# A graph network's edge counts: three buckets' digits summed in one number, in nine column blocks

## The chip, the core and the metric

The kernel runs on one core of a Trainium2 chip. The metric is the device time of one execution in microseconds (us), the median of several runs. TensorE, VectorE (DVE), ScalarE (ACT) and GpSimd (POOL) work in parallel, each on its own list of instructions, and SyncE (SP) starts most transfers; they wait for one another by semaphores. Each engine has a sequencer that handles the instructions in order: it computes registers, takes branches, waits, and hands the rest to the engine.

## The reference, cut to what matters

A graph of 3125 nodes and 103125 edges (sorted by destination) goes through four layers: two SAGE sums with means, four GCN convolutions, an equivariant convolution with edge weights, and two GAT attentions, each layer with a residual and a layer norm. Six of the sums over edges have no weight on an edge beyond what can be put on the nodes:

```python
def _segment_sum(src, seg, n):
    return jax.ops.segment_sum(src, seg, n)
agg = jax.ops.segment_sum(h[src] * coef[:, None], dst, num_segments=x.shape[0])
```

For these six it is enough to know how many edges go from node s to node d. The kernel counts that once, as a matrix of 3200 x 3200 small integers, and each of the six sums is then a product with that matrix. The count is what the change is about.

## The kernel before

The nodes are padded to NP = 3200, that is 25 buckets (BUCKETS) of P = 128. The edges are cut into 806 tiles of 128; a tile whose edges belong to two buckets of destinations is taken once for each. This makes 830 items, padded to ITEMS_RUN = 832 = 52 turns (TURNS) of 16 (RING). An item is a pair (tile, bucket). Which bucket and which tile an item has is computed at run time (L1149 to L1163), stored by SP to memory (`item_d`, L325 to L328) and loaded back as rows: `bk_row` holds the bucket of each item (L329), `first_tiles` the tile (L330). TensorE waits for both rows at L668.

The edge count runs in this way. For each item VectorE writes two matrices of zeros and ones in bf16: `src_hot` (L1187), 128 edges by 3200 nodes, with a one where the edge's source is, by comparing a row of node numbers (`node_iota16`, centred about MID so that f16 holds them) with the source column `src_f`; and `dst_hot` (L1189), 128 edges by 128 places in the bucket, by comparing `iota` with `dloc`. There are four copies of each (CRING), so VectorE can be up to four items ahead; it waits for `count_done` (L1186). TensorE (`count_edges`, L613 to L628) reads the item's bucket from `bk_row` into a register (L620), waits until ScalarE has emptied the accumulator of the bucket before (`count_zeroed`, L622) and VectorE has written the item (`count_ready`, L623), and then multiplies each of the 25 blocks of 128 columns of `src_hot` with `dst_hot`, adding into its own 128 of 3200 columns of the accumulator `acc`, 7 of PSUM's 8 banks (L625). Items come in the order of their buckets, about 33 in a row for each. When the last item of a bucket is done, ScalarE (L951 to L965) copies the 3200 columns to `counts` in fp8 (L958), zeroes the accumulator (L961), and sums what exceeds MOST = 15 into `over` (L964); up to 15, fp8 holds a count exactly. TensorE may not touch the next bucket before the accumulator is zero. At the end VectorE adds up `over` (L1193), TensorE adds over the partitions (L671), and a flag (L1195) is set if any count was above 15; then all six sums take another way, by gathers (`gather_pass`), which doesn't run here.

Ahead of the count, on the path to it: GpSimd gathers the destinations and sources of the items' tiles (L461, L462, recorded at L451), VectorE casts them (L1168 to L1170), TensorE transposes them (L664), and VectorE copies the results (L1175 to L1177) and casts the row of node numbers to f16 (L1180). Behind the count: the first sum begins with transposes (L539) and the products with the counts (L634).

Two more places are used for comparison. `weighted_pass` (L590 to L611), later in the kernel, adds products into a place of the accumulator that depends on the item's bucket: where four items share a bucket, the place is computed once (L605); where they don't, each reads its bucket from `bk_row` (L610) and computes its place (L611); both record their matmul at L598. And `copy_w` (L1029) is a group of four ScalarE instructions whose scale is at a column computed from a register, k x 16 + 4 x j.

Of the kernel before, what the change touches and what calls it, by code (L numbers as in the profile page):

```python
# [26 lines left out]
I32 = mybir.dt.int32  # L27
BF16 = mybir.dt.bfloat16
F16 = mybir.dt.float16
F8 = mybir.dt.float8e4  # L30
ALU = mybir.AluOpType
ACT = mybir.ActivationFunctionType
AX = mybir.AxisListType.X

P = 128
# [32 lines left out]
QUADS = RING // GROUP  # L68
CRING = 4
MOST = 15  # L70
CSPLIT = NP // 2
PASSES = 6
# [8 lines left out]
def gnn_kernel(nc, io, out):  # L81
    with ExitStack() as ctx:
# [60 lines left out]
        small = sb("small", [P, 48])  # L143
        over = gat[:, 0:BUCKETS + 1]

# [4 lines left out]
        item_f, thresh = rows[:, 0:8 * IBLK], rows[:, P:P + BUCKETS]  # L150
        item_i = sb("item_i", [P, 2 * IBLK], I32)
        thresh_i = sb("thresh_i", [P, BUCKETS - 1], I32)
# [5 lines left out]
        rp_d = dram("rp_d", [NP + P])  # L158
        item_d = dram("item_d", [2, IPAD], I32)
        alt_tab = dram("alt_tab", [NP, D])  # L160
# [18 lines left out]

        src_hot = mem[:, 2 * SLOT:2 * SLOT + CRING * CSPLIT].bitcast(BF16)  # L180
        dst_hot = hot[:, 0:CRING * P // 2].bitcast(BF16)
        node_iota = G[5]
        node_iota16 = G[4][:, 0:CSPLIT].bitcast(F16)
        src_f = G[4][:, CSPLIT:CSPLIT + IPAD]
        over_junk = G[5][:, 0:CSPLIT].bitcast(BF16)
        tw_ring = big[:, SLOT:SLOT + 2 * ZR * P]
        tw_act, tw_th = big[:, SLOT + 2 * ZR * P:SLOT + 3 * ZR * P], G[6][:, 0:ZR * P]
# [113 lines left out]
        def _(sp):  # L301
# [22 lines left out]
            sp.wait_ge(S("items_ready"), 1)  # L324
            for r in range(2):  # L325
                sp.dma_start(item_d[r].rearrange("(c p) -> p c", p=P),
                             item_i[:, r * IBLK:(r + 1) * IBLK]).then_inc(S("item_out"), 16)
            sp.wait_ge(S("item_out"), 32)  # L328
            load(bk_row[:], item_d[0:1, 0:ITEMS_RUN], "item_in")  # L329
            load(first_tiles, item_d[1:2, 0:ITEMS_RUN], "item_in")  # L330

# [35 lines left out]
            load(tile_row, item_d[1:2, :], "item_in")  # L367
            sp.wait_ge(S("item_in"), 48)

# [69 lines left out]
        def _(pool):  # L439
# [6 lines left out]

            pool.iota(node_iota, [[1, NP]], base=-MID, channel_multiplier=0,
                      allow_small_or_imprecise_dtypes=True).then_inc(S("node_iota"), 1)
# [79 lines left out]
        def _(pe):  # L528
# [138 lines left out]
            pe.wait_ge(S("itemsT_used"), 1)  # L667
            pe.wait_ge(S("item_in"), 32)  # L668
            count_edges()
            pe.wait_ge(S("over"), 1)  # L670
            pe.matmul(side[:, 0:1], ones[:, 0:P], over[:, BUCKETS:BUCKETS + 1], start=True, stop=True).then_inc(S("over_ps"), 1)  # L671
            alt = alt_flag(pe)
# [255 lines left out]
        def _(act):  # L928
# [19 lines left out]

            act.sem_inc(S("count_zeroed"), 1)
            act.wait_ge(S("items_ready"), 1)  # L950
            for b in range(BUCKETS):  # L951
                if b < BUCKETS - 1:
                    last_item = act.value_load(thresh_i[0:1, b:b + 1], min_val=0, max_val=ITEMS)
                    hold(act, S("count_done"), last_item + (CRING + 1))
                else:
                    act.wait_ge(S("count_done"), ITEMS_RUN + CRING)
                column = counts[:, :, b * P:(b + 1) * P]
                nc.scalar.activation(column, acc.rearrange("p (s d) -> p s d", d=P), ACT.Copy,  # L958
                                     saturate=True).then_inc(S("count_copied"), 1)
                act.wait_ge(S("count_copied"), b + 1)  # L960
                nc.scalar.activation(acc, acc, ACT.Copy, scale=0.0).then_inc(S("count_zeroed"), 1)  # L961
                if b:
                    act.wait_ge(S("over_seen"), b)
                nc.scalar.activation(over_junk.rearrange("p (s d) -> p s d", d=P), column, ACT.Relu, bias=small[:, 1:2],  # L964
                                     accum_out=over[:, b:b + 1]).then_inc(S("over_seen"), 1)  # L965
            alt = alt_flag(act)
# [124 lines left out]
        def _(dve):  # L1091
# [83 lines left out]
            vec.tensor_copy(dloc[:], ps[:, 0:IPAD])  # L1175
            vec.tensor_scalar(src_f, ps[:, 1024:1024 + IPAD], float(MID), None, ALU.subtract)
# [15 lines left out]
            dve.wait_ge(S("over_seen"), BUCKETS)  # L1192
            vec.tensor_reduce(over[:, BUCKETS:BUCKETS + 1], over[:, 0:BUCKETS], AX, ALU.add).then_inc(S("over"), 1)  # L1193
# [8 lines left out]

            dve.wait_ge(S("item_in"), 32)

# [578 lines left out]
```

## Time and profile before

| what | time |
|---|---|
| median of 3 runs | 8094.21 us (8087.93 to 8097.89) |
| span of the profiled execution | 8095.8 us |
| edge count, first matmul to the last | 1386.4 us |

In the profile PE is TensorE's matmuls, PEld its weight loads, PEldq the instructions that TensorE's sequencer handles itself (registers, branches, waits), DVEq, ACTq and SPq the same of other engines. Busy time leaves such instructions out. "issue" is idle time in which an engine waited for nothing that the profile shows. The granted clock of TensorE is a share of 2.4 GHz; 0.5 is the lower of its two levels, 1.2 GHz. A matmul's own duration (216 to 219 ns here) includes its way through the array; matmuls overlap, so the distance of their starts is what they cost.

### The profile page before, as it was taken

The page shows a single profiled execution, that of the slowest core. Times are in us where ns is not written, and L with a number is a line of the kernel's source. Part 1 is how long each engine was busy: PE and PEld are TensorE (multiplying, and loading weights), DVE is VectorE, ACT ScalarE, POOL GpSimd, SP SyncE. Part 2 cuts the span into 40 slices and gives each one's busy share as a digit, 9 for nine tenths or more (in the row PEclk, how much of TensorE's full clock was granted, in tenths as well). Part 3 has the DMA queues.
Part 4 walks back from the last instruction along what each step waited for, and adds up shares of the span by engine and source line. Part 5 has one row for each costly group of instructions (what it writes and reads, how often), then busy time and mean ns, then how long its engine had stood idle before and what let it go on. Part 6 is the DMA issues. An engine that isn't in the chain of part 4 may idle for free.

```text
span 8095.8 us, 118614 instructions
## 1 busy us (share of the span) xinstructions
PE 4856.9 (60%) x37222; PEld 3742.7 (46%) x37223; DVE 3603.7 (45%) x6641; ACT 1056.7 (13%) x1909; POOL 3760.8 (46%) x3805
## 2 busy tenths in 40 slices
PE   2889898898977777765776660344443550344443
PEld 2888888644535555542444430233333440333332
DVE  4777777412136666656111114222223783222225
ACT  0111111100113333322222220000000110000001
POOL 1000000000017777740777773677775563777773
PEclk9999999999989989987777765555555665555555
DMA  3000000000011111110000001211111001111111
GB/s 45 0 0 0 0 0 0 0 9 1 1 41 51 50 50 50 51 34 15 7 3 3 3 3 58 59 50 50 50 50 37 10 2 51 48 50 50 50 50 30
DMA packets 181241, 224.32 MB, mean 28 GB/s; under 512 B 114621, under 2 KB 135997, under 8 KB 179114
## 3 DMA queue, kind: packets, MB, share of 16 engines
q0 software_dynamic: 122512, 174.57, 9.2%
q1 hardware_dynamic: 58650, 48.65, 2.1%
q8 instruction: 55, 0.90, 0.0%
q14 instruction: 24, 0.20, 0.0%
HBM read 198.30 MB, written 24.65 MB: 28 GB/s over the span
## 4 chain that ended last, share of the span: by engine, by line
PE 31%; POOL 28%; issue 16%; DVE 11%; DMA 9%; ACT 3%; DVEq 2%; POOLq 0%; SPq 0%; ACTq 0%
POOL rings L451 25%; PE ps L625 14%; DMA rings<-tab,idx_ring 8%; PE ps L634 8%; PE ps L598 5%; DVE mem L1291 2%; DVE rings L1269 2%; PE ps L533 1%; POOL gat L451 1%; ACT mem L958 1%; ACT ps L961 1%; PE ps L559 1%; DVE mem L1497 1%; DVE idx_ring L1223 1%; POOL mem L451 1%
## 5 line engine op out<-in xcount | busy, mean ns | idle before, releaser
L451 POOL DMA_INDIRECT rings<-tab,idx_ring x2496 | 2517.1, 1008 | 896.5 <-issue 703.7
L598 PE MATMUL ps<-rings 128*128 128x128 f32 x3328 | 905.4, 446 | 1322.0 <-DVE rings L1269 1308.8
L598 PEld LDWEIGHTS ps<-rings 128*128 128x128 f32 x3328 | 750.2, 326 | 1477.2 <-issue 1477.2
L451 POOL DMA_INDIRECT rings<-asrc,idx_ring x1066 | 1012.1, 949 | 701.7 <-issue 322.7
L625 PE MATMUL ps<-rings,mem 128*128 128x128 bf16 x20800 | 1229.1, 224 | 157.8 <-ACT ps L961 142.6
L625 PEld LDWEIGHTS ps<-rings,mem 128*128 128x128 bf16 x20800 | 1215.6, 101 | 171.4 <-issue 153.1
L451 POOL DMA_INDIRECT mem<-in_ea_rows,item_i x7 | 6.6, 944 | 2220.1 <-DVEq L1334 2218.2
L1187 DVE TENSOR_SCALAR mem<-mem 128x3200 bf16<-128x3200 f16 x832 | 876.1, 1053 | 345.2 <-PE ps L625 239.8
L1269 DVE TENSOR_TENSOR rings<-rings,mem 128x512 f32<-128x512 f32 x416 | 289.7, 696 | 1098.8 <-DMA rings<-tab,idx_ring 1098.8
L758 PE MATMUL ps<-mem,rings 128*128 128x256 f32 x1664 | 470.2, 432 | 333.4 <-DVE mem L1392 224.4
L634 PE MATMUL ps<-mem 128*128 128x512 fp8e4 (+1 forms) x3150 | 616.9, 358 | 22.4 <-ACT mem L971 13.1
L758 PEld LDWEIGHTS ps<-mem,rings 128*128 128x128 f32 x1664 | 336.3, 213 | 410.1 <-issue 363.9
L814 PE MATMUL ps<-mem,weights 128*128 128x416 f32 x496 | 305.6, 708 | 294.3 <-DVE mem L1462 290.2
L634 PEld LDWEIGHTS ps<-mem 128*128 128x128 bf16 x3150 | 290.4, 98 | 340.0 <-issue 15.2
L1253 DVE TENSOR_TENSOR rings<-iota,dloc 128x512 f32<-128x512 f32 x624 | 429.4, 689 | 0.3 <-issue 0.3
L933 ACT ACTIVATE mem<-mem 128x512 f32<-128x512 f32 (+1 forms) x63 | 35.1, 580 | 2750.4 <-DVE mem L1286 2750.4
L814 PEld LDWEIGHTS ps<-mem,weights 128*128 128x128 f32 x496 | 116.5, 260 | 412.6 <-DVE mem L1462 342.4
L1223 DVE COPY idx_ring<-srcI 128x8 int32 (+1 forms) x312 | 61.4, 197 | 544.9 <-PE ps L598 544.3
L741 PEld LDWEIGHTS ps<-weights,mem 100*128 100x128 f32 x1664 | 226.8, 197 | 116.4 <-issue 116.2
L1367 DVE TENSOR_TENSOR mem<-rings,mem 128x384 f32<-128x384 f32 x208 | 116.6, 560 | 345.4 <-DMA rings<-tab,idx_ring 345.4
L807 PE MATMUL ps<-mem,rings 128*128 128x416 f32 x496 | 263.7, 641 | 9.8 <-DMA mem<-tw_d 9.8
L1588 DVE COPY mem<-rings 128x52 f32 (+1 forms) x62 | 12.5, 201 | 562.7 <-DMA rings<-asrc,idx_ring 562.7
(279 smaller groups left out, 5394.8 us busy)
## 6 DMA issues: line engine op xcount, KB each, us to landing
rings<-tab,idx_ring POOLq DMA_INDIRECT x2496
rings<-asrc,idx_ring POOLq DMA_INDIRECT x1066, 2.3
mem<-in_ea10T SPq DMA_DIRECT2D x832, 5.0 KB
run<-mem SPq DMA_DIRECT2D x4, 1612.0 KB, 5.2
mem<-seg_d SPq DMA_DIRECT2D x2, 3224.0 KB, 10.4
mem<-nodevec_d SPq DMA_DIRECT2D x3, 1600.0 KB, 6.9
tab<-mem SPq DMA_DIRECT2D x3, 1600.0 KB, 6.2
seg_d<-mem SPq DMA_DIRECT2D x1, 3224.0 KB, 9.1
```

What stands on the lines that cost most here:

```text
L451: pool.indirect_dma_start(dst, None, table, bass.IndirectOffsetOnAxis(index, 0)).then_inc(S(sem), 16)
L598: return pe.matmul(ps[:, bass.ds(place, P)], hot[:, u * P:(u + 1) * P], rows[:, u * P:(u + 1) * P], start=False, stop=False, skip_group_ch ...
L625: last = pe.matmul(ps[:, k * P:(k + 1) * P], src_hot[:, c * NP + k * P:c * NP + (k + 1) * P], dst_hot[:, c * P:(c + 1) * P], start=False, ...
L634: pe.matmul(ps[:, a:b], parts16[part][:, k * P:(k + 1) * P], counts[:, k, a:b], start=(part == 0 and k == 0), stop=False, skip_group_check ...
L741: last = pe.matmul(ps[:, (2 + g % 2) * 512 + j * P:(2 + g % 2) * 512 + (j + 1) * P], hid_ring[:, ((g % 2) * GROUP + j) * P:((g % 2) * GROU ...
L758: last = pe.matmul(ps[:, o:o + 256], hot[:, u * P:(u + 1) * P], msg_ring[:, m:m + 256], start=(j == 0 or not together), stop=(j == GROUP - ...
L807: pe.matmul(ps[:, (q % 2) * 512:(q % 2) * 512 + TW_COLS], taln, tw_ring[:, a:a + TW_COLS], start=True, stop=True).then_inc(S("tw1"), 1)
L814: pe.matmul(ps[:, (2 + q % 2) * 512:(2 + q % 2) * 512 + TW_COLS], w["taw2"], tw_act[:, q * TW_COLS:(q + 1) * TW_COLS], start=True, stop=Tr ...
L1187: vec.tensor_scalar(src_hot[:, c * NP:(c + 1) * NP], node_iota16, src_f[:, bass.ds(i * RING + u, 1)], None, ALU.is_equal)
L1253: return vec.tensor_tensor(cut(hot[:, g * GROUP * P:(g + 1) * GROUP * P], P), iota[:].unsqueeze(1).to_broadcast([P, GROUP, P]), wide(dloc[ ...
L1269: vec.tensor_tensor(cut(group, C), cut(group, C), wide(pT[:, bass.ds(k * (4 * GROUP), 4 * GROUP)], C), ALU.mult).then_inc(S("item_ready"), 1)
L1291: link(vec.reciprocal(rstd[:, a:b], rstd[:, a:b]))
```

## The change

The count goes into fewer columns. The source nodes are cut into three ranges of 1152 (CW = 9 x 128). `src_hot` has 1152 columns in place of 3200 and compares with `src_col`, the source's place in its range; `dst_hot` carries a weight in place of a one: 1 for the first range, 256 for the second, 65536 for the third (`src_weight`). One number of the accumulator so holds three counts as bytes. TensorE makes 9 products for an item in place of 25. A bucket needs 1152 columns, so there are two accumulators of three banks, taken in turn by even and odd buckets. Which one an item takes is computed with the items (bucket and 1, times CSLOT = 1536), stored and loaded as a third row (`slot_row`), and read by TensorE into a second register for each item; the products go to `slot + k * P`. `count_zeroed` starts at 2 in place of 1.

ScalarE copies the 1152 columns as integers to `packed`, zeroes the accumulator, spreads the three bytes of each number with three instructions to `counts`, and makes two sums in place of one: all counts of a column, and what exceeds 15. The flag now also rises when the sum of all counts isn't the number of edges.

```diff
+CBLOCKS = 9
+CDIGITS = 3
+CBASE = 256
+CW = CBLOCKS * P
+CSLOT = 3 * 512
...
+        def packed_at(b):
+
+            return ps[:, (b % 2) * CSLOT:(b % 2) * CSLOT + CW]
...
-            for r in range(2):
+            for r in range(3):
...
             load(bk_row[:], item_d[0:1, 0:ITEMS_RUN], "item_in")
+            load(slot_row[:], item_d[2:3, 0:ITEMS_RUN], "item_in")
...
                         b = pe.value_load(bk_row[0:1, bass.ds(i * RING + u, 1)], min_val=0, max_val=BUCKETS - 1)
+                        slot = pe.value_load(slot_row[0:1, bass.ds(i * RING + u, 1)], min_val=0, max_val=CSLOT)
 
                         pe.wait_ge(S("count_zeroed"), b + 1)
                         pe.wait_ge(S("count_ready"), i * RING + (u + 1))
-                        for k in range(BUCKETS):
-                            last = pe.matmul(ps[:, k * P:(k + 1) * P], src_hot[:, c * NP + k * P:c * NP + (k + 1) * P],
+                        for k in range(CBLOCKS):
+                            last = pe.matmul(ps[:, bass.ds(slot + k * P, P)],
+                                             src_hot[:, c * CW + k * P:c * CW + (k + 1) * P],
...
-            act.sem_inc(S("count_zeroed"), 1)
+            act.sem_inc(S("count_zeroed"), 2)
             act.wait_ge(S("items_ready"), 1)
+
+            def unpack(b):
+
+                column = counts[:, :, b * P:(b + 1) * P]
+                digits = packed[b % 2].bitcast(U8).rearrange("p (k d four) -> p four k d", four=4, d=P)
+                for g in range(CDIGITS):
+                    k = min(CBLOCKS, BUCKETS - g * CBLOCKS)
+                    nc.scalar.activation(column[:, g * CBLOCKS:g * CBLOCKS + k, :], digits[:, g, 0:k, :], ACT.Copy,
+                                         saturate=True).then_inc(S("count_copied"), 1)
+                act.wait_ge(S("count_copied"), (CDIGITS + 1) * (b + 1))
+                if b:
+                    act.wait_ge(S("over_seen"), 2 * b)
+                junk = over_junk.rearrange("p (s d) -> p s d", d=P)
+                nc.scalar.activation(junk, column, ACT.Identity,
+                                     accum_out=over[:, BUCKETS + b:BUCKETS + b + 1]).then_inc(S("over_seen"), 1)
+                act.wait_ge(S("over_seen"), 2 * b + 1)
+                nc.scalar.activation(junk, column, ACT.Relu, bias=small[:, 1:2],
+                                     accum_out=over[:, b:b + 1]).then_inc(S("over_seen"), 1)
...
+                nc.scalar.copy(packed[b % 2], packed_at(b)).then_inc(S("count_copied"), 1)
+                act.wait_ge(S("count_copied"), (CDIGITS + 1) * b + 1)
+                nc.scalar.activation(packed_at(b), packed_at(b), ACT.Copy, scale=0.0).then_inc(S("count_zeroed"), 1)
+                unpack(b)
...
+            link(vec.tensor_scalar(item_i[:, 2 * IBLK:3 * IBLK], item_i[:, 0:IBLK], 1, None, ALU.bitwise_and))
+            link(vec.tensor_scalar(item_i[:, 2 * IBLK:3 * IBLK], item_i[:, 2 * IBLK:3 * IBLK], float(CSLOT), None, ALU.mult))
...
-            link(vec.tensor_copy(node_iota16, node_iota))
+            vec.tensor_copy(node_iota16, node_iota)
+            vec.tensor_scalar(src_col, src_f, float(CW), -float(CW), ALU.is_ge, ALU.mult)
+            link(vec.tensor_scalar(src_weight, src_f, float(CW), float(CBASE - 1), ALU.is_ge, ALU.mult))
+            link(vec.tensor_tensor(src_col, src_col, src_f, ALU.add))
+            link(vec.tensor_scalar(src_tmp, src_f, 2.0 * CW, -float(CW), ALU.is_ge, ALU.mult))
+            link(vec.tensor_tensor(src_col, src_col, src_tmp, ALU.add))
+            link(vec.tensor_scalar(src_tmp, src_f, 2.0 * CW, float(CBASE * CBASE - CBASE), ALU.is_ge, ALU.mult))
+            link(vec.scalar_tensor_tensor(src_weight, src_weight, 1.0, src_tmp, ALU.add, ALU.add))
...
-                    vec.tensor_scalar(src_hot[:, c * NP:(c + 1) * NP], node_iota16,
-                                      src_f[:, bass.ds(i * RING + u, 1)], None, ALU.is_equal)
-                    vec.tensor_scalar(dst_hot[:, c * P:(c + 1) * P], iota[:], dloc[:, bass.ds(i * RING + u, 1)], None,
-                                      ALU.is_equal).then_inc(S("count_ready"), 1)
...
+                    vec.tensor_scalar(src_hot[:, c * CW:(c + 1) * CW], node_iota16,
+                                      src_col[:, bass.ds(i * RING + u, 1)], None, ALU.is_equal)
+                    vec.tensor_scalar(dst_hot[:, c * P:(c + 1) * P], node_iota16[:, 0:P],
+                                      dloc[:, bass.ds(i * RING + u, 1)], src_weight[:, bass.ds(i * RING + u, 1)],
+                                      ALU.is_equal, ALU.mult).then_inc(S("count_ready"), 1)
...
+            vec.scalar_tensor_tensor(misfit, high_sum, float(OVER_WEIGHT), all_sum, ALU.mult,
+                                     ALU.subtract).then_inc(S("over"), 1)
...
-            vec.tensor_scalar(flag[:], side[0:1, 0:1], 0.0, None, ALU.is_gt).then_inc(S("flag"), 1)
+            vec.tensor_scalar(flag[:], side[0:1, 0:1], (-E + OVER_WEIGHT / 2) / P, None, ALU.is_gt).then_inc(S("flag"), 1)
```

## Rows read from the trace of the kernel before

**Rows 1.** The page: shares of the chain by line, and one costly group.
```profile
POOL rings L451 25%; PE ps L625 14%; DMA rings<-tab,idx_ring 8%; PE ps L634 8%; PE ps L598 5%; DVE mem L1291 2%; DVE rings L1269 2%; PE ps L533 1%; POOL gat L451 1%; ACT mem L958 1%; ACT ps L961 1%; PE ps L559 1%; DVE mem L1497 1%; DVE idx_ring L1223 1%; POOL mem L451 1%
...
L451 POOL DMA_INDIRECT rings<-tab,idx_ring x2496 | 2517.1, 1008 | 896.5 <-issue 703.7
```

**Rows 2.** Stretches: start:end length, busy us of PE PEld DVE ACT POOL, PEclk, DMA.
```profile
143.60:1530.00 1386.40, 1229.10 (x20800) 1215.58 (x20800) 1037.35 (x1662) 206.74 (x96) 0.00 (x0) 0.94 0.02 2
...
263.90:268.50 4.60, 4.56 (x48) 4.56 (x49) 1.25 (x2) 2.87 (x2) 0.00 (x0) 0.57 0.00 0
```

**Rows 3.** Chain in time (start, us, what), one turn; waits (us, times, longest).
```profile
284.35 21.12 PE ps L625 x375
305.79 0.78 issue
307.02 8.56 PE ps L625 x150
...
PE ps L625 <- ACT ps L961: 142.6, 24, 6.0
```

**Rows 4.** TensorE's sequencer in the count, L620 and L623 (xcount: ns min/median/max).
```profile
L620 PEldq FUSED_REGOPS  x1612: 37/146/165, 141.8 to 1527.9; - x180
L620 PEldq TENSOR_LOAD <-bk_row x832: 296/301/502, 141.2 to 1527.6; - x167
L620 PEldq SEQ_ASSERT  x832: 18/18/24, 142.0 to 1528.1; - x167
...
L623 PEldq ALU_OP  x832: 32/32/32, 142.2 to 1528.3; - x167
```

**Rows 5.** L598 in all; L610 and L598 in one mixed group; its weight loads.
```profile
L598 PEldq FUSED_REGOPS  x536: 46/46/60, 5133.6 to 7981.8; - x179
...
L610 PEldq FUSED_REGOPS  x8: 46/98/151, 5175.1 to 5178.3; - x8
L610 PEldq TENSOR_LOAD <-bk_row x4: 298/304/309, 5175.2 to 5177.9; - x4
...
L598 PEldq FUSED_REGOPS  x4: 60/60/60, 5175.9 to 5178.6; - x4
...
5175.99 0.50 PEld L598 LDWEIGHTS ps<-rings 128*128 128x128 f32 x2 [3.87 <-issue]
...
5178.69 0.50 PEld L598 LDWEIGHTS ps<-rings 128*128 128x128 f32 x2 [0.38 <-issue]
```

**Rows 6.** ScalarE's sequencer at L1029, four instructions at offsets from a register.
```profile
L1029 ACTq FUSED_REGOPS  x816: 46/46/80, 2419.3 to 3568.2; - x164
```

**Rows 7.** ScalarE behind the last bucket, in order of time (start, us).
```profile
1530.04 2.84 ACT L958 ACTIVATE mem<-ps 128x3200 fp8e4<-128x3200 f32 x1 [22.29 <-PE ps L625]
1532.91 2.82 ACT L961 ACTIVATE ps<-ps 128x3200 f32<-128x3200 f32 x1
1535.64 2.95 ACT L964 ACTIVATE mem<-mem,small 128x3200 bf16<-128x3200 fp8e4 x1
```

**Rows 8.** VectorE at the first items, in order of time.
```profile
143.30 0.28 DVE L1189 TENSOR_SCALAR rings<-iota,dloc 128x128 bf16<-128x128 f32 x1
143.49 1.05 DVE L1187 TENSOR_SCALAR mem<-mem 128x3200 bf16<-128x3200 f16 x1
...
144.46 0.28 DVE L1189 TENSOR_SCALAR rings<-iota,dloc 128x128 bf16<-128x128 f32 x1
```

**Rows 9.** The way to the first item, in order of time.
```profile
111.84 0.97 SPq L326 DMA_DIRECT2D item_d<-item_i  x2
...
123.48 0.29 SPq L303 DMA_DIRECT2D bk_row<-item_d  x1
...
131.25 0.63 DVE L1168 CAST mem<-mem 128x896 f32<-128x896 int32 x1 [19.17 <-DMA mem<-in_src_rows,item_i]
...
132.57 1.09 DVE L1170 TENSOR_TENSOR mem<-mem,rings 128x896 f32<-128x896 f32 x1
...
140.13 1.83 DVE L1180 CAST mem<-mem 128x3200 f16<-128x3200 f32 x1
```

More of the change, by code:

```diff
@@ L30 @@
 F8 = mybir.dt.float8e4
+U8 = mybir.dt.uint8
 ALU = mybir.AluOpType
@@ L69 @@
 CRING = 4
+CBLOCKS = 9
[3 more added lines that the diff above has]
+CSLOT = 3 * 512
+assert CW <= CSLOT and CBLOCKS * CDIGITS >= BUCKETS
 MOST = 15
+OVER_WEIGHT = 8
 CSPLIT = NP // 2
@@ L143, in gnn_kernel @@
         small = sb("small", [P, 48])
-        over = gat[:, 0:BUCKETS + 1]
+        over = gat[:, 0:2 * BUCKETS + 3]
         quad_tile = gat[0:1, 4 * BUCKETS:4 * BUCKETS + ITEMS_RUN // GROUP].bitcast(I32)
@@ L150, in gnn_kernel @@
         item_f, thresh = rows[:, 0:8 * IBLK], rows[:, P:P + BUCKETS]
-        item_i = sb("item_i", [P, 2 * IBLK], I32)
+        item_i = sb("item_i", [P, 3 * IBLK], I32)
         thresh_i = sb("thresh_i", [P, BUCKETS - 1], I32)
@@ L158, in gnn_kernel @@
         rp_d = dram("rp_d", [NP + P])
-        item_d = dram("item_d", [2, IPAD], I32)
+        item_d = dram("item_d", [3, IPAD], I32)
         alt_tab = dram("alt_tab", [NP, D])
@@ L178, in gnn_kernel @@
         assert 4 * SLOT + 3 * CSPLIT <= 7 * SLOT + 20 * RUN - COUNTS
-        src_hot = mem[:, 2 * SLOT:2 * SLOT + CRING * CSPLIT].bitcast(BF16)
+        src_hot = mem[:, 2 * SLOT:2 * SLOT + CRING * CW // 2].bitcast(BF16)
         dst_hot = hot[:, 0:CRING * P // 2].bitcast(BF16)
-        node_iota = G[5]
-        node_iota16 = G[4][:, 0:CSPLIT].bitcast(F16)
-        src_f = G[4][:, CSPLIT:CSPLIT + IPAD]
+        packed = [mem[:, 2 * SLOT + CRING * CW // 2 + i * CW:2 * SLOT + CRING * CW // 2 + (i + 1) * CW].bitcast(I32)
+                  for i in range(2)]
         over_junk = G[5][:, 0:CSPLIT].bitcast(BF16)
+        node_iota = G[5][:, 0:CW]
+        slot_row = G[5][0:1, CSPLIT:CSPLIT + ITEMS_RUN].bitcast(I32)
+        assert 5 * SLOT + CSPLIT + ITEMS_RUN <= 7 * SLOT + 20 * RUN - COUNTS
+        at_col = 5 * SLOT - 4 * IPAD - CW // 2
+        node_iota16 = mem[:, at_col:at_col + CW // 2].bitcast(F16)
+        src_f, src_col, src_weight, src_tmp = (mem[:, at_col + CW // 2 + i * IPAD:at_col + CW // 2 + (i + 1) * IPAD]
+                                               for i in range(4))
+        assert 2 * SLOT + CRING * CW // 2 + 2 * CW <= at_col
+        def packed_at(b):
+            return ps[:, (b % 2) * CSLOT:(b % 2) * CSLOT + CW]
         tw_ring = big[:, SLOT:SLOT + 2 * ZR * P]
@@ L367, in _ @@
             load(tile_row, item_d[1:2, :], "item_in")
-            sp.wait_ge(S("item_in"), 48)
+            sp.wait_ge(S("item_in"), 64)
             sp.wait_ge(S("scaled"), 1)
@@ L445, in _ @@
                       allow_small_or_imprecise_dtypes=True).then_inc(S("iotas"), 1)
-            pool.iota(node_iota, [[1, NP]], base=-MID, channel_multiplier=0,
+            pool.iota(node_iota, [[1, CW]], base=0, channel_multiplier=0,
                       allow_small_or_imprecise_dtypes=True).then_inc(S("node_iota"), 1)
@@ L667, in _ @@
             pe.wait_ge(S("itemsT_used"), 1)
-            pe.wait_ge(S("item_in"), 32)
+            pe.wait_ge(S("item_in"), 48)
             count_edges()
             pe.wait_ge(S("over"), 1)
-            pe.matmul(side[:, 0:1], ones[:, 0:P], over[:, BUCKETS:BUCKETS + 1], start=True, stop=True).then_inc(S("over_ps"), 1)
+            pe.matmul(side[:, 0:1], ones[:, 0:P], over[:, 2 * BUCKETS + 2:2 * BUCKETS + 3], start=True,
+                      stop=True).then_inc(S("over_ps"), 1)
             alt = alt_flag(pe)
@@ L956, in _ @@
                     act.wait_ge(S("count_done"), ITEMS_RUN + CRING)
[L957 to L965, printed above, removed]
+                nc.scalar.copy(packed[b % 2], packed_at(b)).then_inc(S("count_copied"), 1)
+                act.wait_ge(S("count_copied"), (CDIGITS + 1) * b + 1)
+                nc.scalar.activation(packed_at(b), packed_at(b), ACT.Copy, scale=0.0).then_inc(S("count_zeroed"), 1)
+                unpack(b)
             alt = alt_flag(act)
@@ L1175, in _ @@
             vec.tensor_copy(dloc[:], ps[:, 0:IPAD])
-            vec.tensor_scalar(src_f, ps[:, 1024:1024 + IPAD], float(MID), None, ALU.subtract)
+            vec.tensor_copy(src_f, ps[:, 1024:1024 + IPAD])
             vec.tensor_copy(srcI[:], ps[:, 1024:1024 + IPAD]).then_inc(S("itemsT_used"), 1)
@@ L1186, in _ @@
                     dve.wait_ge(S("count_done"), i * RING + (u + 1))
-                    vec.tensor_scalar(src_hot[:, c * NP:(c + 1) * NP], node_iota16,
-                                      src_f[:, bass.ds(i * RING + u, 1)], None, ALU.is_equal)
-                    vec.tensor_scalar(dst_hot[:, c * P:(c + 1) * P], iota[:], dloc[:, bass.ds(i * RING + u, 1)], None,
-                                      ALU.is_equal).then_inc(S("count_ready"), 1)
-            dve.wait_ge(S("over_seen"), BUCKETS)
-            vec.tensor_reduce(over[:, BUCKETS:BUCKETS + 1], over[:, 0:BUCKETS], AX, ALU.add).then_inc(S("over"), 1)
+                    vec.tensor_scalar(src_hot[:, c * CW:(c + 1) * CW], node_iota16,
[3 more added lines that the diff above has]
+                                      ALU.is_equal, ALU.mult).then_inc(S("count_ready"), 1)
+            dve.wait_ge(S("over_seen"), 2 * BUCKETS)
+            high_sum, all_sum, misfit = (over[:, 2 * BUCKETS + i:2 * BUCKETS + i + 1] for i in range(3))
+            link(vec.tensor_reduce(high_sum, over[:, 0:BUCKETS], AX, ALU.add))
+            link(vec.tensor_reduce(all_sum, over[:, BUCKETS:2 * BUCKETS], AX, ALU.add))
+            vec.scalar_tensor_tensor(misfit, high_sum, float(OVER_WEIGHT), all_sum, ALU.mult,
+                                     ALU.subtract).then_inc(S("over"), 1)
             dve.wait_ge(S("over_ps"), 1)
-            vec.tensor_scalar(flag[:], side[0:1, 0:1], 0.0, None, ALU.is_gt).then_inc(S("flag"), 1)
+            vec.tensor_scalar(flag[:], side[0:1, 0:1], (-E + OVER_WEIGHT / 2) / P, None, ALU.is_gt).then_inc(S("flag"), 1)
             alt = alt_flag(dve)
@@ L1201, in item_columns @@
                 dve.wait_ge(S(sem), n)
-            dve.wait_ge(S("item_in"), 32)
+            dve.wait_ge(S("item_in"), 48)
             buckets_f, same = rows[0:1, 0:ITEMS_RUN], hot[0:1, 0:ITEMS_RUN // GROUP]
```

2 lines of the change are left out of this document (1 added, 1 removed).

## The prediction

> **What bounds the kernel now.** I read the page first, for the shares and the chain of work that ended last [rows 1]: one stage stands out in the first slices, L625, with 14% of the whole chain, and it is the stage that the change rewrites. The reader is to see that no other stage is touched: the chain's gathers (L451) and sums (L634, L598) keep their code and their data. Second, the stretch view of the edge count [rows 2]: 1386.4 us, 20800 matmuls, TensorE busy 1229 us. Third, the chain in order of time [rows 3], which tells how the stage runs. A turn of 16 items shows 375 matmuls in 21.12 us, so (21.12 - 0.22)/374 = 55.9 ns for a pair of weight load and matmul, and 25 x 55.9 ns = 1.40 us for an item. Between turns stands 0.78 us of "issue", and at each of 24 bucket changes TensorE stands still for some 5.9 us (142.6 us in all), because the accumulator has to be copied and zeroed by ScalarE (L958, L961: 2.84 and 2.82 us [rows 7]) before the next bucket may start. 832 items x 1.40 = 1165 us; 24 changes with 142.6 us of standstill and 1.9 us each of a slower stretch behind it (below) = 188 us; 51 turn ends (a turn is 307.02 - 284.35 = 22.67 us, 16 items are 22.4) = some 14 us. That makes 1367 of the 1386 us; most of the rest is in the first turns.
>
> Fourth, and this decides, the instructions that TensorE's own sequencer handles before an item's matmuls [rows 4]. They don't count as busy and stand on no chain. For the one value that an item reads, the bucket number, there are per item an address computation of about 42 ns (37 to 46), a register load of 301 ns, a range computation of 146 ns and an assertion of 18 ns; then two computations of 32 ns for the waits (L623, and the same at L622). That is 571 ns of execution (0.95 us with the gaps below), and the sequencer does it in order, one after another. Today it is hidden: the 25 pairs of the item before take 1.40 us in the array meanwhile.
>
> What such a sequence costs with the gaps between its members is seen where TensorE is bound by it, in the weighted sums when four tiles have different buckets [rows 5]: the first weight loads of its four products at L598 start between 5175.99 and 5178.69, so a product takes 2.70/3 = 0.90 us, each time with 0.4 us of "issue" ahead of it. In each period stand five register instructions of 46, 304, 151, 18 and 60 ns, 579 ns in all; the rest, (900 - 579)/5 = 64 ns, is the gap behind each, with the dispatch of the loads and matmuls in it.
>
> **The change part by part.** TensorE, an item: 9 pairs instead of 25, 9 x 55.9 ns = 0.50 us of array time, a saving of 0.89 us. But the sequencer's part grows. (a) A second value is read, slot, from a row of its own: another address, load, range and assertion, 42 + 301 + 146 + 18 + 4 x 64 = 763 ns. Two reads are 1526 ns. (b) The two wait computations stay: 2 x (32 + 64) = 192 ns. (c) The output address was a constant and becomes slot + k x 128, another for each k. No row has this on TensorE nine times over, so I bound it. Where instructions differ by a constant in a register's offset, the trace has a register computation for each: ScalarE's L1029, four per group at k x 16 + 4 x j, has 816 of them for 832 activations, 46 ns each [rows 6]. On TensorE, a place that differs costs 60 ns [rows 5]. So nine times (46 to 60) + 64 ns, 0.99 to 1.12 us; I take 1.04. The bound from below is the group with one bucket, where four matmuls share a single computation (of 416 groups 40 are mixed, and 376 + 4 x 40 are the 536 computations of [rows 5]); that needs the same address, and here no two are the same.
>
> The sum for an item is 1.53 + 0.19 + 1.04 = 2.76 us of sequencer against 0.50 us of array: the sequencer becomes the bound, at twice the present 1.40 us. 832 x 2.76 = 2296 us. A turn end costs between the 0.3 us that it adds now and the 0.78 us of its "issue" [rows 3]; I take 0.5, as it has nothing to hide behind, 26 us. With some 5 us for the first turn the stage takes 2327 us, 940 us more than now.
>
> Other parts. The bucket change: with two accumulators and an item count of about 33 per bucket, the next bucket runs while ScalarE empties the last one, so the 188 us of the changes go; this is already in the sum, which has no such term. ScalarE's cover is a bucket's time of 33 x 2.76 = 91 us. Its work there, scaled by columns from 2.84, 2.82 and 2.95 us for 3200 [rows 7]: two steps at 1152 columns (1.1 us each), three unpackings (3.2 us together), two sums over 3200 (2.95 each), 11.3 us. Hidden even if the strided bytes read several times slower. VectorE, an item: 0.97 us start to start for the 3200 columns and 0.19 us for the 128 [rows 8]; at 1152 columns 0.35 (in proportion) to 0.45 us (a straight line through both), and the second step at most a little over 0.19. So 0.6 us, under 2.76 us. The ring of four keeps it three items ahead.
>
> Lower clock: at the stretch behind a standstill the granted clock is 0.57, that is mostly the lower level of 1.2 GHz, and 48 matmuls take 4.56 us, 95 ns each [rows 2]. With bursts of nine and idle between, TensorE may stay at that level; nine take 0.86 us then, still under 2.76 us. No cost.
>
> Start: the path to the first item runs over the 14 row gathers, VectorE and the transposes [rows 9]. Two more small steps before the gathers are 0.4 us. Behind the transposes the cast of 3200 columns (1.83 us) shrinks to 1152 (0.7 us), and seven steps over 896 columns come in: four with one source (0.63 us, as the casts at L1168) and three with two (1.09 us, as L1170), 5.8 us. Together 4.5 + 0.4 = 5 us later. SP stores a third row of items and loads it among the other two, whose loads it begins to issue at 123.5 us [rows 9]; TensorE asks for them behind the transposes, at 140 us, so 16 us of cover make the third free. Without it, it would cost between 0.5 us (an issue, half of 0.97) and 5.8 us (half of the 11.6 us from the first store to the first load). End: behind the last matmul ScalarE now has 11.3 us instead of 8.6 before the flag is known [rows 7], 3 us more.
>
> The Trainium skill has a rule against the new read: its page "DMA: Bandwidth & Descriptors", section "Latency and other measured facts", gives a tensor_load a floor of about 600 ns. By that page the new read would cost 0.3 us more, 832 x 0.3 = 250 us in all (an estimate). The trace doesn't agree: 832 such loads took 301 ns in the median [rows 4], and they are the same instruction from the same kind of row.
>
> Sum against the profiled execution: 8095.8 + 940 + 5 + 3 = 9044 us. Its span stands 1.6 us over the median of the runs, so I predict 9043.
>
> **The rivals.** *The array or VectorE sets the pace* (faster). If TensorE's sequencer ran both reads and the nine addresses beside the queued matmuls of earlier items, an item would cost what the slowest engine needs, VectorE's 0.6 us: 832 x 0.6 + 26 + 5 = 530 us, 856 us less, 7247 us. This decides once the sequencer's work per item is under 0.6 us. For it speaks that today's 0.95 us is fully hidden. Against it: it is hidden behind 1.40 us, it is serial, and two reads alone are 1.5 us. The Trainium skill's page "TensorE: Matmul & The Clock Gate", section "Back-to-back issue gap", sets the spacing of a load and matmul pair at 128 columns at about 81 ns by both operations and the reorder window, without a sequencer term; by it nine pairs would be 0.73 us and the kernel land near 7350 us (an estimate). The trace has 55.9 ns a pair, and the periods of [rows 5], which no pair explains. 0.07.
>
> *The nine addresses are computed once, or in one instruction* (slower, but less). Then an item is 1.53 + 0.19 + 0.12 = 1.84 us, the stage 1561 us, the kernel 8277 us. L1029's count speaks against it. 0.05.
>
> *More per address.* If each place came with a range computation and an assertion, as each read does (146 + 18 + 2 x 64 = 0.29 us), an item would be 5.4 us, the kernel about 11,250 us. L598 has dynamic places without them [rows 5]. 0.03.
>
> *The change doesn't do what it says.* If the new test of the counts raised the flag, all six sums would go over gathers instead of counts. A pass of 832 gathers with its idle is (2517 + 897)/3 = 1.14 ms, and the six sums by counts are 8% of the chain, 0.65 ms [rows 1], so 6 x 1.14 - 0.65 = 6.2 ms more, 15.2 ms with the forecast for the count. The test compares exact small integers. 0.01.
>
> **How the numbers follow.** Forecast 0.83, the others as said, and 0.01 for a time within 0.2% (about what a measurement of this kernel can tell from no change). The gap of 64 ns carries 19 of the terms of an item, so the forecast's own bounds come from it: at 56 ns and 46 ns addresses an item is 1.46 + 0.18 + 0.92 = 2.56 us, 8877 us in all; at 72 ns and 60 ns it is 1.59 + 0.21 + 1.19 = 2.99 us, 9233 us. That range, 8880 to 9230, holds 0.8. Faster 0.07, same 0.01, slower 0.92.
>
> **What would show it.** In the changed kernel's profile the count should be some 2330 us long, TensorE busy in well under half of it, the idle time put down to "issue", ScalarE's zeroing in no wait, nine register computations an item at the matmul's line, two loads of about 300 ns an item, and VectorE waiting on TensorE for over 2 us an item. A stage near 0.6 us an item, or a stage with VectorE or ScalarE as the releaser of TensorE, would make the prediction wrong; fewer than 7488 register computations at the matmul's line would point to the second rival.

## The result, and the profile after

The changed kernel takes 9112.12 us in the median of four runs (9108.06 to 9115.71), against 8096.05 us of the kernel before in the same runs: a ratio of 1.1255, 95% interval 1.1239 to 1.1271. It is slower by an eighth, although TensorE makes 7488 matmuls in the count where it made 20800. The profiled execution has a span of 9110.0 us, 1014 us more than the one before.

First the page of the changed kernel: shares of the chain by line, and the costliest groups of the new count.

```profile
PE 27%; POOL 24%; issue 23%; DVE 14%; DMA 8%; DVEq 2%; ACT 1%; POOLq 0%; SPq 0%
...
L646 PE MATMUL ps<-rings,mem 128*128 128x128 bf16 x7488 | 1090.8, 286 | 1306.1 <-DVE rings L1235 1213.5
...
L646 PEld LDWEIGHTS ps<-rings,mem 128*128 128x128 bf16 x7488 | 779.5, 104 | 1617.5 <-issue 1457.7
```

The same line of the kernel before, from its trace:

```profile
L625 PE MATMUL ps<-rings,mem 128*128 128x128 bf16 x20800 | 1229.1, 224 | 157.8 <-ACT ps L961 142.6 <-DVE rings L1189 9.5 <-issue 5.5
```

The count's matmul line has 1306 us of idle time where it had 158, and the weight loads of the same line put 1458 us of theirs down to "issue". The page names VectorE's L1235 as what ended the matmuls' waits; that reading is wrong, as the sequencer's rows and an experiment below show.

The stretch of the count (start:end, length, busy us of PE, PEld, DVE, ACT, POOL, granted clock, DMA share), against [rows 2]:

```profile
154.20:2546.30 2392.10, 1090.84 (x7488) 779.53 (x7488) 617.45 (x1662) 268.99 (x216) 0.00 (x0) 1.00 0.01 1
```

2392 us in place of 1386: 1006 of the 1014 us are here. VectorE works 617 us of it in place of 1037, ScalarE 269 in place of 207. The chain in order of time, against [rows 3]:

```profile
997.61 1.32 PE ps L646 x9
999.83 0.62 issue
1000.45 1.32 PE ps L646 x9
1002.68 0.62 issue
1003.30 1.32 PE ps L646 x9
```

An item takes 1003.30 - 1000.45 = 2.85 us, with 1.32 us from its first matmul's start to the end of the ninth. What fills the rest is in the sequencer's rows (xcount: ns min/median/max), against [rows 4]:

```profile
L640 PEldq FUSED_REGOPS  x1612: 42/151/165, 148.1 to 2543.7; - x180
L640 PEldq TENSOR_LOAD <-bk_row x832: 297/303/500, 147.5 to 2543.3; - x167
...
L641 PEldq FUSED_REGOPS  x1664: 46/101/156, 148.4 to 2544.4; - x185
L641 PEldq TENSOR_LOAD <-mem x832: 296/301/324, 148.5 to 2544.0; - x167
L641 PEldq SEQ_ASSERT  x832: 18/18/18, 149.1 to 2544.6; - x167
...
L646 PEldq FUSED_REGOPS  x7488: 42/46/51, 154.1 to 2545.9; - x198
```

There are two reads of about 300 ns for each of the 832 items, and 7488 address computations at the matmul's line, one for each matmul. The same rows for the 2.85 us from 1000.4 us on, which hold the nine addresses of one item and then the reads and waits of the next (xcount: ns min/median/max, then first and last start in us), put in order of time:

```profile
L646 PEldq FUSED_REGOPS  x9: 42/46/46, 1000.4 to 1001.4; - x9
L640 PEldq TENSOR_LOAD <-bk_row x1: 299/299/299, 1001.6 to 1001.6; - x1
L641 PEldq TENSOR_LOAD <-mem x1: 299/299/299, 1002.3 to 1002.3; - x1
L643 PEldq ALU_OP  x1: 32/32/32, 1003.0 to 1003.0; - x1
L644 PEldq ALU_OP  x1: 32/32/32, 1003.1 to 1003.1; - x1
```

The parts follow one another and fill the 2.85 us. In the trace, from the first instruction of a part to the first of the next and in the mean over the 832 items, the first read takes 0.75 us, the second 0.76, the two waits 0.19 and the nine addresses with their loads and matmuls 1.15. L644 is the wait for VectorE. At the very first item TensorE does wait there: the wait's computation starts at 149.3 us and the first address computation at 154.1. Later it doesn't: what follows L644 starts 0.1 us behind it, as what follows L643 does.

```profile
L644 PEldq ALU_OP  x832: 32/32/32, 149.3 to 2544.8; - x167
```

### The profile page after: what moved, and what is told of

It reads as the page before. It is cut to its first block, busy times and chain, and to the rows that moved or that the text cites. A ratio compares the mean times of both kernels' runs of the same rounds, so it can differ in the third digit from the quotient of the medians.

```text
span 9110.0 us, 102968 instructions
## 1 busy us (share of the span) xinstructions
PE 4706.1 (52%) x23910; PEld 3298.8 (36%) x23911; DVE 3186.1 (35%) x6652; ACT 1121.6 (12%) x2034; POOL 3756.2 (41%) x3805
## 4 chain that ended last, share of the span: by engine, by line
PE 27%; POOL 24%; issue 23%; DVE 14%; DMA 8%; DVEq 2%; ACT 1%; POOLq 0%; SPq 0%
POOL rings L471 22%; PE ps L646 12%; PE ps L656 7%; DMA rings<-tab,idx_ring 7%; PE ps L618 5%; DVE rings L1235 3%; DVE mem L1343 2%; DVE rings L1321 2%; PE ps L553 1%; POOL gat L471 1%; DVE mem L1233 1%; PE ps L579 1%; DVE mem L1549 1%; DVEq L1233 1%; POOL mem L471 1%
## 5 line engine op out<-in xcount | busy, mean ns | idle before, releaser
L646 PE MATMUL ps<-rings,mem 128*128 128x128 bf16 x7488 | 1090.8, 286 | 1306.1 <-DVE rings L1235 1213.5
L646 PEld LDWEIGHTS ps<-rings,mem 128*128 128x128 bf16 x7488 | 779.5, 104 | 1617.5 <-issue 1457.7
L1233 DVE TENSOR_SCALAR mem<-mem 128x1152 bf16<-128x1152 f16 x832 | 432.7, 520 | 1764.5 <-PE ps L646 1764.2
L999 ACT CAST mem<-ps 128x1152 int32<-128x1152 f32 x25 | 28.0, 1119 | 2166.3 <-PE ps L646 2166.3
L1235 DVE TENSOR_SCALAR rings<-mem,dloc 128x128 bf16<-128x128 f16 x832 | 256.2, 308 | 0.0
```

The costliest lines, as they stand in the source:

```text
L646: last = pe.matmul(ps[:, bass.ds(slot + k * P, P)], src_hot[:, c * CW + k * P:c * CW + (k + 1) * P], dst_hot[:, c * P:(c + 1) * P], start= ...
L1233: vec.tensor_scalar(src_hot[:, c * CW:(c + 1) * CW], node_iota16, src_col[:, bass.ds(i * RING + u, 1)], None, ALU.is_equal)
L1235: vec.tensor_scalar(dst_hot[:, c * P:(c + 1) * P], node_iota16[:, 0:P], dloc[:, bass.ds(i * RING + u, 1)], src_weight[:, bass.ds(i * RING ...
```

## The experiments

The theory: TensorE's sequencer does an item's register work in order, and the changed kernel gives it 2.85 us of it, while array, VectorE and ScalarE all need less. Rival A: VectorE is late, as the page has it. Rival B: the matmuls themselves have become slower (they last 287 ns in the median and start 124 ns apart in the median, where the kernel before had 55.9 ns from start to start [rows 3]).

**A fixed place, one read.** One accumulator, no computed address, no second read.

```diff
-            return ps[:, (b % 2) * CSLOT:(b % 2) * CSLOT + CW]
+            return ps[:, 0:CW]
-                        slot = pe.value_load(slot_row[0:1, bass.ds(i * RING + u, 1)], min_val=0, max_val=CSLOT)
-                            last = pe.matmul(ps[:, bass.ds(slot + k * P, P)],
+                            last = pe.matmul(ps[:, k * P:(k + 1) * P],
-            act.sem_inc(S("count_zeroed"), 2)
+            act.sem_inc(S("count_zeroed"), 1)
```

> The changed kernel with one accumulator at a fixed place: no second read, no computed output address, and a bucket waits again until ScalarE has copied and zeroed 1152 columns. Theory (TensorE's sequencer sets the pace; a read 0.75 us, the two waits 0.19, an address 0.124): what is left is 0.75 + 0.19 + the dispatch of 18 instructions, some 0.15 us, so 1.05 to 1.1 us an item, count some 960 us, kernel 7680 us. Rival A (VectorE sets the pace, as the chain of the changed kernel has it, its steps ahead of TensorE's): VectorE's part is not changed, so no gain, 9112 us or the bucket waits more. Rival B (the matmuls themselves are slower, 287 ns each and 124 ns apart): no gain either.

Measured: 7614.86 us, 0.94 of the kernel before (0.9384 to 0.9416). The count takes 896 us. VectorE's two steps are the same as in the changed kernel, so rival A falls as the bound at 2.85 us, and so does rival B: the nine matmuls are now 0.67 us from first start to last end. In order of time:

```profile
499.87 0.67 PE L645 MATMUL ps<-rings,mem 128*128 128x128 bf16 x9 [0.30 <-issue]
...
500.83 0.67 PE L645 MATMUL ps<-rings,mem 128*128 128x128 bf16 x9 [0.29 <-DVE rings L1234]
...
501.67 0.52 DVE L1232 TENSOR_SCALAR mem<-mem 128x1152 bf16<-128x1152 f16 x1 [0.22 <-PE ps L645]
...
501.81 0.67 PE L645 MATMUL ps<-rings,mem 128*128 128x128 bf16 x9 [0.30 <-DVE rings L1234]
```

An item takes 0.98 us, a little under the 1.05 expected (the dispatch of 18 instructions hides more than thought). It is still the sequencer: VectorE, too, waits for TensorE (0.22 us before its step).

**A fixed place, both reads.** As above, but the line with `slot = pe.value_load(...)` stays; its value isn't used.

> As the kernel with one accumulator at a fixed place, but the second register read stays for each item, its value unused. Theory: 0.75 us more per item than with one read, 832 x 0.75 = 620 us, kernel 8300 us. If reads ran beside one another or beside the matmuls, no difference: 7680 us. Against the changed kernel the difference is the nine addresses alone, 9 x 0.124 = 1.1 us an item less the dispatch of 0.15, 800 us.

Measured: 8246.42 us, one run.

```profile
501.36 1.14 PE L646 MATMUL ps<-rings,mem 128*128 128x128 bf16 x9 [0.61 <-issue]
503.12 1.14 PE L646 MATMUL ps<-rings,mem 128*128 128x128 bf16 x9 [0.62 <-issue]
```

An item takes 503.12 - 501.36 = 1.76 us. The second read costs 1.76 - 0.98 = 0.78 us an item and 8246 - 7615 = 631 us of the kernel, with no other line changed. One thing did differ: the granted clock of this run's count is 0.50, where the run with one read has 0.94. Its nine matmuls take 1.14 us and not 0.67, but that is still under the item's 1.76. Against the changed kernel the nine addresses cost 2.85 - 1.76 = 1.09 us an item, 866 us of the kernel where 800 were expected.

**One read, the place computed.** Two accumulators and nine addresses stay, but the place comes from the register that is there.

```diff
-                        slot = pe.value_load(slot_row[0:1, bass.ds(i * RING + u, 1)], min_val=0, max_val=CSLOT)
+                        slot = (b % 2) * CSLOT
```

> The changed kernel, but the accumulator's place is computed from the bucket's register (b mod 2 times 1536) and not read: nine addresses stay, one read goes. Theory: 2.85 - 0.75 + 0.05 to 0.1 for the arithmetic = 2.15 to 2.2 us an item, kernel 8530 to 8570 us. Rival A and B: 9112 us.

Measured: 8528.97 us (one run), 583 us less than the changed kernel by one line.

```profile
506.42 1.31 PE L646 MATMUL ps<-rings,mem 128*128 128x128 bf16 x9 [0.86 <-issue]
508.55 1.31 PE L646 MATMUL ps<-rings,mem 128*128 128x128 bf16 x9 [0.83 <-issue]
```

2.13 us an item. This run tests the parts, which come from the other runs: 0.98 us with one read and a fixed place and 1.09 us for the nine addresses make 2.07, and the arithmetic on the bucket lengthens an item's first address computation from 42 to 104 ns in the traces, 0.06 us, which makes 2.13. (That 0.98 + 0.78 + 1.09 = 2.85 is no test, as two of the parts are differences.)

**The kernel before, with a second read.**

```diff
                         b = pe.value_load(bk_row[0:1, bass.ds(i * RING + u, 1)], min_val=0, max_val=BUCKETS - 1)
+                        again = pe.value_load(bk_row[0:1, bass.ds(i * RING + u, 1)], min_val=0, max_val=BUCKETS - 1)
```

> The kernel before, with a second read of the bucket for each item, its value unused; 25 matmuls at fixed places as before. Theory: the sequencer's part of an item is 0.77 us from the read to the waits and 0.58 us from there to the next read (dispatch of 50 instructions and the next address), 1.35 us and just hidden behind 1.40 us of matmuls; with 0.75 us more it is 2.1 us and sets the pace: 832 x 0.7 = 580 us more, 8680 us. If 0.2 us of the dispatch overlaps otherwise, 8500 us. Rival (a read is hidden while 25 matmuls run): 8096 us.

Measured: 8577.28 us (one run), 481 us more than the kernel before in the same runs.

```profile
L621 PEldq TENSOR_LOAD <-bk_row x832: 295/301/323, 144.6 to 2005.5; - x167
L621 PEldq FUSED_REGOPS  x832: 146/146/156, 144.9 to 2005.9; - x167
...
502.31 1.57 PE L626 MATMUL ps<-rings,mem 128*128 128x128 bf16 x25 [0.42 <-issue]
504.30 1.57 PE L626 MATMUL ps<-rings,mem 128*128 128x128 bf16 x25 [0.42 <-issue]
```

An item takes 1.99 us in place of 1.40, with the 25 matmuls as dense as before (1.57 us from first start to last end). This read needed no address of its own, as it is the same one twice: one computation in place of two, so 301 + 146 + 18 + 3 x 64 = 657 ns and not 0.75 us. 1.99 - 0.66 = 1.33 us is what the sequencer needs in the kernel before. It was hidden behind 1.40 us of matmuls with 0.07 us to spare, so there any register work beyond that would have come out in full.

**More work for VectorE.** In the changed kernel a third step for each item, written to a place that nobody reads.

```diff
+                    vec.tensor_scalar(hot[:, 256 + c * 448:256 + (c + 1) * 448].bitcast(BF16), node_iota16[:, 0:896],
+                                      src_col[:, bass.ds(i * RING + u, 1)], None, ALU.is_equal)
```

> The changed kernel, with a third VectorE step of 896 columns in each item, written to an unused place (some 0.36 us more per item). Theory: VectorE is three items ahead and not late, so no change: 9112 us within 0.3%. Rival A (TensorE waits for VectorE, as the chain and the list of idle time of the changed kernel say, 1213 us): 832 x 0.36 = 300 us more, 9410 us.

Measured: 9116.71 us (9112.7 to 9120.72), where the changed kernel has 9112.12: no difference that these runs can tell. Rival A falls for good, although this profile, too, puts the waits down to VectorE (us in total, times, longest):

```profile
PE ps L646 <- DVE rings L1237: 1301.4, 829, 5.2
...
501.23 0.31 DVE L1237 TENSOR_SCALAR rings<-mem,dloc 128x128 bf16<-128x128 f16 x1
...
501.79 1.31 PE L646 MATMUL ps<-rings,mem 128*128 128x128 bf16 x9 [1.51 <-DVE rings L1237]
...
503.25 0.52 DVE L1233 TENSOR_SCALAR mem<-mem 128x1152 bf16<-128x1152 f16 x1 [1.71 <-PE ps L646]
```

The step that ends at 501.23 + 0.31 = 501.54 us is the last one to raise the semaphore before TensorE's burst at 501.79 us, so it is named. But VectorE begins an item when the one four places ahead is done, so what it wrote there is needed three bursts later. The waiting is VectorE's, 1.71 us an item.

**One read for four items.** One accumulator at a fixed place, and the bucket is read from the row that `weighted_pass` uses later (`quad_row`), whose making is moved ahead of the count.

```diff
+                    for g in range(QUADS):
+                        one_bucket = pe.value_load(quad_row[0:1, bass.ds(i * QUADS + g, 1)], min_val=0, max_val=BUCKETS)
...
+                        with pe.If(one_bucket > 0):
+                            pe.wait_ge(S("count_zeroed"), one_bucket)
+                            for u in range(g * GROUP, (g + 1) * GROUP):
+                                products(u)
+                        with pe.Else():
+                            for u in range(g * GROUP, (g + 1) * GROUP):
+                                b = pe.value_load(bk_row[0:1, bass.ds(i * RING + u, 1)], min_val=0, max_val=BUCKETS - 1)
+                                pe.wait_ge(S("count_zeroed"), b + 1)
+                                products(u)
```

> One accumulator at a fixed place, and the bucket is read once for four items where they share one (some 190 of 208 groups); otherwise for each item. Theory: the sequencer needs (0.75 + 0.25 for the branch + 0.1)/4 + 0.1 + 0.2 = 0.55 us an item, under VectorE's free pace of 0.65 us, so VectorE is the bound: 832 x 0.65 = 544 us, 25 bucket changes of some 3 us, mixed groups and turn ends 60 us: count some 680 us, kernel 7400 us, below both kernels. If something else holds the pace at 1.05 us, as with one read per item, 7680 us.

Measured: 7389.83 us, 0.9122 of the kernel before (0.9107 to 0.9137), faster than both kernels. The count takes 667 us.

```profile
399.90 2.18 PE L646 MATMUL ps<-rings,mem 128*128 128x128 bf16 x36 [0.50 <-DVE rings L1257]
...
401.67 0.51 DVE L1255 TENSOR_SCALAR mem<-mem 128x1152 bf16<-128x1152 f16 x1
402.10 0.30 DVE L1257 TENSOR_SCALAR rings<-mem,dloc 128x128 bf16<-128x128 f16 x1
402.32 0.51 DVE L1255 TENSOR_SCALAR mem<-mem 128x1152 bf16<-128x1152 f16 x1
402.41 2.18 PE L646 MATMUL ps<-rings,mem 128*128 128x128 bf16 x36 [0.32 <-DVE rings L1257]
```

Now VectorE is without a gap, 0.65 us an item, and TensorE makes 36 matmuls in a row and waits for it. This is the pace of the first rival of the prediction; it needed another form of the loop.

**Without the third row of items.** As the last one, with SP's third store and load and the two VectorE steps for it taken out (`range(3)` back to `range(2)`).

> The kernel that reads the bucket once for four items, without the third row of items: no third store and load of SP, and without the two VectorE steps that make it. Theory: the third store's 896 small pieces share the transfer engines with the row gathers, so the last gather lands about 2.9 us after its issue as in the kernel before, not 7.4 us as with three rows; the first matmul comes 5 us earlier (4.5 and 0.4), the kernel takes 5 us less, 7385 us. Rival (the later landing has another cause): 0.4 us earlier only.

Measured: 7393.89 us (7383.37 to 7403.1), which can't be told from 7389.83. But the profiles show what it is about: the landing of the last row gather in the chain, first of the kernel before, then of the changed kernel, then of this one.

```profile
128.30 2.86 DMA mem<-in_src_rows,item_i
```

```profile
130.07 7.38 DMA mem<-in_src_rows,item_i
```

```profile
131.54 2.89 DMA mem<-in_src_rows,item_i
```

With three rows it takes 7.4 us (8.15 in the kernel with one read for four items), with two 2.9 us. The third row isn't free: it delays the last gather by 4.5 us in the changed kernel, and taking it out of the kernel with one read for four items brought 5.3 us back. Not the last gather alone is late. The median time from issue to landing of the seven gathers of the sources, with two rows (kernel before) and with three (changed kernel):

```profile
mem<-in_src_rows,item_i POOLq DMA_INDIRECT x7, 4.5
```

```profile
mem<-in_src_rows,item_i POOLq DMA_INDIRECT x7, 11.8
```

Store and load of the third row were taken out together. But the changed kernel begins to issue its loads of the rows at 134.78 us, behind the issue of all gathers, so it is the store that makes the earlier ones late. By what it holds them up, no run shows.

**Two accumulators at fixed places.** As the last one, with the second accumulator back, each in a branch of its own.

```diff
+                            with pe.If(one_bucket % 2 > 0):
+                                for u in range(g * GROUP, (g + 1) * GROUP):
+                                    products(u, lambda k: slice(k * P, (k + 1) * P))
+                            with pe.Else():
+                                for u in range(g * GROUP, (g + 1) * GROUP):
+                                    products(u, lambda k: slice(CSLOT + k * P, CSLOT + (k + 1) * P))
...
+                                products(u, lambda k: bass.ds((b % 2) * CSLOT + k * P, P))
```

> As the kernel with one read for four items and two rows, but with the two accumulators in turn, each with fixed places in a branch of its own, chosen by a second branch on the same register. Theory: the sequencer needs (0.75 + 2 x 0.25 + 0.1)/4 + 0.26 = 0.6 us an item, just under VectorE's 0.65 us, so the bucket changes' 60 us of waiting for ScalarE and some refilling go: 60 to 75 us less than with one place, about 7320 us. Rival: the second branch and the items that are read singly make the sequencer late again, and the gain is under 30 us.

Measured: 7462.94 us, 69 us more than with one accumulator. The theory fails, and the rival has the direction; a loss neither foresaw. The second accumulator did take away what it should: TensorE's waits for ScalarE's zeroing (us in total, times, longest) fall from 60.3 us to 9.4.

```profile
PE ps L645 <- ACT ps L1009: 60.3, 24, 2.5
```

```profile
PE ps L645 <- ACT ps L1013: 9.4, 11, 0.9
```

But the 20 mixed groups must compute their places again, and run at the pace of the experiment with one read:

```profile
291.19 1.31 PE L645 MATMUL ps<-rings,mem 128*128 128x128 bf16 x9 [0.88 <-issue]
293.36 1.31 PE L645 MATMUL ps<-rings,mem 128*128 128x128 bf16 x9 [0.85 <-issue]
```

2.17 us an item where a fixed place has 0.98, so 80 x 1.2 = 95 us if none of it is hidden. By the starts of the matmuls in the two traces, the 20 mixed groups take 179 us together where they took 129: 50 us more. The other 188 groups take 571 us where they took 543, although they wait less for ScalarE. (That is 78 us in the count, of which 69 are left in the kernel.) How the other groups' part divides between the second branch and the longer code wasn't separated.

## Why the prediction was right, point by point

*What bounds the count.* Right. The register work that [rows 4] showed hidden is what sets the pace after, and the experiment on the kernel before shows how near it was: 1.33 us of 1.40, where the prediction's 0.95 us had left out the dispatch of the 50 loads and matmuls.

*The second read, 763 ns.* Right: 0.78 us by itself, 0.76 in the changed kernel's own trace. The load took 301 ns, so the figure of the Trainium skill's page "DMA: Bandwidth & Descriptors" (section "Latency and other measured facts"), a floor of about 600 ns for a tensor_load, doesn't agree with this load from a row on the chip.

*The nine addresses, 1.04 us.* Right in kind: one computation for each, 46 ns, as ScalarE's [rows 6] had it, 7488 in all. Too small in size: in the changed kernel's trace the nine take 1.15 us an item, a little outside the 0.99 to 1.12 us that the prediction allowed. (The 1.09 us of the experiments is a difference to a kernel that still has to hand on the 18 loads and matmuls.) The starts are 124 ns apart in the median, 46 ns and 78 ns of gap, and 128 ns in the mean, where 116 were taken. I took 64 ns of gap, an average over the members of a read and a product; behind an address, where a weight load and a matmul are dispatched, it is longer. 0.11 us an item is 91 us, and this is the term that put the forecast (9043) under the 9112 measured. The other terms gave a part of it back, most of all the two reads, 1.51 us in place of 1.53, which is 14 us.

*The turn end and the count in all.* A turn end takes 0.49 us in the trace, 0.5 forecast. For the count 2327 us were forecast and 2392 measured, the difference as said.

*ScalarE, VectorE, bucket changes.* Right: no wait for ScalarE's zeroing in the changed kernel, and a third VectorE step costs nothing.

*Start.* Half right. VectorE's new steps came as worked out (seven steps from 147.10 to 152.95 us; the 4.5 us behind the transposes are 4.7 by the prediction's own terms, and were 4.3). But the third store was costed at nothing, on the ground that TensorE asks for its row late. That looked at who waits for the store and not at what is in flight beside it, the row gathers, which are on the path and landed 4.5 us later. The first matmul came 10.6 us later, not 5; the first gather came 1.7 us later, 0.4 us of it by the two new steps and 1.3 us ahead of any step that the change touches.

*End.* The last bucket's path from the last matmul's end to the next stage's first transpose took 13.5 us in place of 10.4, 3 us more as forecast.

*The signs.* Most came as named: two loads of 300 ns and nine register computations an item, no wait for ScalarE's zeroing, VectorE waiting 2.1 us an item for TensorE, TensorE busy 46% of the count. One did not: VectorE as TensorE's releaser was to make the prediction wrong, and the page has just that, with 1213.5 us, while only the weight loads' idle time stands under "issue". The sign was badly chosen. A wait is put down to the last step that raised the semaphore, whether or not it was needed; the sequencer's rows and the third VectorE step tell the two apart.

*The first rival.* It had the right bound for another kernel: without the per-item register work VectorE does set the pace, at 0.65 us an item where the rival took 0.6, which is 42 us, and 7390 us were reached where 7247 were worked out. That sum also left out the bucket changes of a single accumulator (60 us of waiting, and refilling), the mixed groups and the making of the row ahead of the count.

## What to carry to other kernels

Count the instructions that an engine's sequencer does itself, with their gaps, and set their sum beside the engine's work: in this kernel a value read into a register cost 0.75 us and a computed operand address 0.12 to 0.13 us, as much as thirteen and two of the matmuls. They are free only as long as the engine has that much work queued, and a change that makes the engine's work shorter takes their cover away. Read once for several iterations, and keep addresses fixed: the fastest kernel here gave up the second accumulator. Putting the choice between the two places into branches cost 69 us here, and no run compares such branches alone with computed addresses. Where a page puts a wait down to an engine, see first whether that engine is itself waiting.

## What the runs showed that was not expected

The granted clock of the count is 1.00, the upper level of 2.4 GHz, in the changed kernel, and 0.50, the lower one of 1.2 GHz, in the run with more work for VectorE, with the same pattern on TensorE (bursts of nine, 124 ns apart in the median, every 2.85 us) and the same time. The stretch of that run, and the durations of its matmuls (ns min/median/max):

```profile
159.00:2550.50 2391.50, 1090.70 (x7488) 779.54 (x7488) 919.03 (x2493) 268.94 (x216) 0.00 (x0) 0.50 0.01 1
...
L646 PE MATMUL ps<-rings,mem x7488: 282/287/288, 159.0 to 2550.2; 128*128 128x128 bf16 x198
```

The same row of the changed kernel, of the run with a fixed place and both reads (granted clock 0.50) and of the run with a fixed place and one read (0.94):

```profile
L646 PE MATMUL ps<-rings,mem x7488: 283/287/288, 154.2 to 2546.0; 128*128 128x128 bf16 x198
```

```profile
L646 PE MATMUL ps<-rings,mem x7488: 283/314/315, 153.9 to 1676.7; 128*128 128x128 bf16 x198
```

```profile
L645 PE MATMUL ps<-rings,mem x7488: 218/219/315, 153.9 to 1049.4; 128*128 128x128 bf16 x198
```

With fixed places the durations go with the granted clock, 314 ns and 219 ns. With computed places they are 287 ns at either level; why, wasn't settled. The pace didn't depend on it, and the four runs of the changed kernel say the same: the granted clock of the whole execution was 0.776, 0.641, 0.642 and 0.774, and the times were 9111.95, 9108.06, 9112.29 and 9115.71 us.
